# Attention and feed-forward layer on 8 cores: projections in a PSUM bank of their own, one output bank, interleaved preludes and transposes

## The edit

- Q, K and V projections go to a PSUM bank of their own (`fillb`), one unit of 512 columns at a time, in two pieces spread evenly over the main pass. The ring is left to first-pass scores, maximum rows and the output projection of slab 0.
- Both heads of a pair write one output bank (`ops`), one after the other; VectorE copies a finished head to SBUF (`n0`), and GpSimd multiplies by the reciprocal for both heads at once.
- Layer norm, projections and first pass of group 0 are interleaved with its own main pass, a quarter of the sequence at a time; VectorE applies the norm for the first sequence, and GpSimd clears the buffers.
- The weights of a group are loaded one group earlier.
- Output projection, residual and second layer norm: slab 0's 8 tiles run inside attention groups 8 to 15, the other 24 tiles run in slab 0's w1/w2 layer, one after each output block from the third on, and the rows go through `xn2_hbm` to be transposed by DMA at the start of the h1 layer.
- The w3 output of one block of 128 columns is transposed right after the next block's matmuls, added into a slab-wide tile and stored.
- The last quarter of the weight casts moves behind the attention stage.

The core of the diff:

```diff
+    def weave(self, g, items, streams):
+        done = [0] * len(streams)
+        spare = len(self.fill)
+        for n, (qc, h, kt) in enumerate(items):
+            self.add("s2", g, qc, h, kt)
+            self.late.append((g, qc, h, kt))
...
+            if pieces:
+                self.add(*pieces.pop(0))
+            elif given < (n + 1) * spare // len(items) and self.fill:
+                unit = self.fill.pop(0)
+                given += 1
+                self.add(*unit, 0)
+                pieces.append(unit + (1,))
+            if len(self.late) > 3:
+                self.value(self.late.pop(0))
...
+        self.add("n0", g, qc, h)
+        self.norms += [("n2", g, qc, h)] + [("n3", g, qc)] * h
...
-    sps = [st.enter_context(nc.psum_tensor(f"sps{k}", [128, 512], F32)).ap() for k in range(2)]
-    ops = [st.enter_context(nc.psum_tensor(f"ops{k}", [128, 512], F32)).ap() for k in range(2)]
+    spair = st.enter_context(nc.psum_tensor("spair", [128, 1024], F32)).ap()
+    opair = st.enter_context(nc.psum_tensor("opair", [128, 1024], F32)).ap()
+    sps = [spair[:, :512], spair[:, 512:]]
+    ops, fillb = opair[:, :512], opair[:, 512:]
...
+    def tiles_after(oc):
+        first = NTC + (oc - 2) * PER
+        return range(max(NTC, first), min(max(NTC, first + PER), NT)) if oc >= 2 else range(0)
... values()
-                t.wait_ge(s_n3, num[("n3",) + before + (h,)])
+                t.wait_ge(s_n0, num["n0", g, qc, 0] if h == 1 else num[("n0",) + before + (1,)])
... normalise()
-        if step == "n1":
+        if step == "n0":
             v.wait_ge(s_av, num["av", g, qc, h, 4 * qc + 3])
-            v.transpose(lt[h][o], ops[h][l]).then_inc(s_n1, 1)
+            v.transpose(lt[o], ops[l]).then_inc(s_n1, 1)
+            if u >= 2 and h == 0:
+                v.wait_ge(s_n3, u - 1)
+            v.tensor_copy(oc_[u % 2][o], ops[o]).then_inc(s_n0, 1)
... GpSimd
+    def scale_out(p, event):
+        p.wait_ge(s_n2, num["n2", g, qc, 1])
+        p.tensor_tensor(out=oT[u % 2], in0=oc_[u % 2], in1=rt, op=ALU.mult).then_inc(s_n3, 1)
... sync program, w1/w2 layer of slab 0
                 e.dma_start(out=wf[nw % 3][:, :4 * NCC * 128].rearrange("p (a n) -> p a n", a=2),
                             in_=w12B[2 * n:2 * n + 2].rearrange("a p n -> p a n")).then_inc(s_wf[nw % 3], 16)
+                if s == 0 and n >= 2:
+                    for oc in (2 * n - 1, 2 * n):
+                        if oc > 2:
+                            for q in tiles_after(oc):
+                                prelude_tile(e, q)
...
+    def prelude_tile(e, q):
+        store_x1(e, q)
+        if q + 2 < NT:
+            load_tile(e, q + 2)
+        e.wait_ge(s_ap, B * NQT + q + 1)
+        e.dma_start(out=xn2_hbm[q * 128:(q + 1) * 128, :], in_=xn2(q)).then_inc(s_xs[q % 2], 16)
... tensor program
+                    if s == 0:
+                        for q in tiles_after(oc):
+                            t.wait_ge(s_ol[q % 2], 16 * (q // 2 + 1))
+                            if q == NTC:
+                                t.wait_ge(s_ex, plan.total["s2"])
+                            else:
+                                t.wait_ge(s_x1, q)
+                            for c in range(4):
+                                proj_piece(t, spair, q, c)
+                    elif oc == 1:
+                        finish_group(t, s * NCC - 1)
...
-                if oc >= 3 and s + 1 < NSW:
-                    proj_tile(t, (s + 1) * NTC + oc - 3)
-            if s + 1 < NSW:
-                for i in range(NCC - 3, NTC):
-                    proj_tile(t, (s + 1) * NTC + i)
-            t.wait_ge(s_ye, (s + 1) * NCC * TH)
-            for i in range(NTC):
-                if q > 0:
-                    t.wait_ge(s_x2, q)
-                for oc in range(NCC):
-                    m = t.transpose(ops[oc // 4][:, oc % 4 * 128: oc % 4 * 128 + 128],
-                                    yT[:, oc * SW + i * 128: oc * SW + i * 128 + 128], identf)
+                if oc >= 1:
+                    finish_group(t, u - 1)
+        finish_group(t, NSW * NCC - 1)
```

More of the change, by code:

```diff
@@ L20, with __init__ @@
 class Plan:
-    def __init__(self, B, T, NHP):
-        NQT, NQC = T // 128, T // 512
+    def __init__(self, B, T, NHP, NTC):
+        NQT, self.NQC = T // 128, T // 512
+        NQC = self.NQC
         G = B * NHP
-        self.events = []
+        self.events, self.late, self.norms, self.fill = [], [], [], []
         for i in range(4):
             self.add("ld", 0, i)
+        for item in self.prepare(0, NQT):
+            self.add(*item)
+        second = self.pass_of(1)
         for qc in range(NQC):
[L34 to L46, removed]
-            side = []
+            side = []
+            if qc + 1 < NQC:
+                side += self.prepare(qc + 1, NQT)
+            if qc == NQC - 1:
+                for c in range(1, NQC):
+                    side += self.qk(1, c) + second[c]
+                for c in range(NQC):
+                    side += self.qk(2, c)
+                for tp in range(NQT // 4):
+                    side += self.v(1, tp)
+            elif qc == NQC - 2:
+                side += self.qk(1, 0) + second[0]
+            self.weave(0, self.main(qc), [side])
+        for g in range(1, G):
+            side, lns = [], []
             if g + 1 < G:
[L49 to L52, removed]
+                for part in self.pass_of(g + 1):
+                    side += part
             if g + 2 < G:
                 for tt in range(NQC):
-                    fill += [("qk", g + 2, tt, c) for c in range(4)]
+                    self.fill += [("q", g + 2, tt), ("k", g + 2, tt)]
             if g // 2 + 1 < G // 2:
@@ L58, in __init__ @@
                 for tp in range(half * (g % 2), half * (g % 2) + half):
[L59 to L68, removed]
-            late = []
[L70 to L86, removed]
+                    self.fill.insert(3 * (tp % half) + 2, ("v", g // 2 + 1, tp))
+            if g < NHP - 1 and B > 1:
+                each = -(-NQT // (NHP - 3))
+                tiles = range((g - 1) * each, min(g * each, NQT))
+                lns = [("ld", 1, i) for i in tiles]
+                for i in tiles:
+                    lns += [("ln", 1, i), ("la", 1, i)]
+            late = []
+            if g >= G - NHP:
+                each = NTC // NHP
+                for i in range((g - G + NHP) * each, (g - G + NHP + 1) * each):
+                    late += [("pl", i), ("pb", i)] + [("pj", i, c) for c in range(4)] + [("pa", i)]
+                late = [None] * len(late) + late
+            items = [x for qc in range(NQC) for x in self.main(qc)]
+            self.weave(g, items, [side, lns, late])
+        while self.late:
+            self.value(self.late.pop(0))
+        for item in self.norms:
             self.add(*item)
@@ L98, in __init__, with main @@
                 holder[k] = e
[L99 to L102, removed]
+                ended[k] = len(self.events) if kind == "pj" else at
+            elif kind == "res":
+                ended[self.slot["pj", e[1], 0]] = at
+            elif kind in ("q", "k", "v") and e[3] == 0:
+                self.before[e] = holder[2]
+                holder[2] = e
         self.total = last
     def add(self, *event):
+        kind = event[0]
         self.events.append(event)
[L107 to L111, removed]
+        if kind in ("q", "k", "v") and event[3] == 1:
+            self.events.append((kind + "e",) + event[1:3])
         if kind == "nt":
             self.events.append(("nr",) + event[1:])
+        if kind == "pj" and event[2] == 3:
+            self.events.append(("res", event[1]))
+    def main(self, qc):
+        return [(qc, h, kt) for h in range(2) for kt in range(4 * qc + 4)]
     def qk(self, g, tt):
-        for c in range(4):
-            self.add("qk", g, tt, c)
+        return [(kind, g, tt, c) for kind in ("q", "k") for c in range(2)]
     def v(self, vg, tp):
-        for c in range(4):
-            self.add("v", vg, tp, c)
+        return [("v", vg, tp, c) for c in range(2)]
     def first_pass(self, g, qc):
@@ L125, in first_pass, with pass_of, prepare @@
         return out + [("nm", g, qc)]
-    def value(self, g, item):
-        qc, h, kt = item
+    def pass_of(self, g):
+        parts = [self.first_pass(g, qc) for qc in range(self.NQC)]
+        for qc in range(self.NQC - 1):
+            parts[qc + 1].insert(2, ("nt", g, qc))
+        parts[-1].append(("nt", g, self.NQC - 1))
+        return parts
+    def prepare(self, qc, NQT):
+        out = []
+        for i in range(4 * qc, 4 * qc + 4):
+            if i + 4 < NQT:
+                out.append(("ld", 0, i + 4))
+            out.append(("ln", 0, i))
+            if i > 4 * qc:
+                out.append(("la", 0, i - 1))
+        out.append(("la", 0, 4 * qc + 3))
+        if qc < 2:
+            out.append(("zero", qc + 1))
```

(168 more changed lines are left out.)

436 lines of the change are left out of this document (218 added, 218 removed).

## The program it belongs to

```python
x = x + attn(layernorm(x))     # 16 heads of 64, causal, T=2048, C=1024; then w_proj, b_proj
x = x + ffn(layernorm(x))
# ffn: h = silu(x@w1.T * s1) * (x@w2.T * s2)      1024 -> 4096
#      h = gelu(h@h1.T * t1); h = gelu(h@h2.T * t2)  4096 -> 4096, twice
#      y = (h@w3.T) * s3                          4096 -> 1024
```

## Where the time went without the edit

| what | us |
|---|---|
| median of 3 runs | 7158.45 |
| the profiled execution's own time | 7158.49 |
| its span in the trace | 7156.9 |
| TensorE (PE) busy | 6319.5 (88%) |
| VectorE (DVE) busy | 1388.4 (19%) |
| ScalarE (ACT) busy | 1483.7 (21%) |
| GpSimd (POOL) busy | 409.7 (6%) |

### One profiled run, no edit

One profiled execution on the slowest core, in us unless ns is written; L12 is line 12 of the kernel. 1 busy time (PEld: TensorE's weight loads), 2 busy tenths in 40 slices (PEclk: granted clock), 3 DMA queues, 4 the chain that ended last, 5 costly groups with the idle time before them and its releaser, 6 DMA issues.

```text
span 7156.9 us, 80571 instructions; the slowest of 8 cores (7111.1 to 7156.9 us)
## 1 busy us (share of the span) xinstructions
PE 6319.5 (88%) x30464; PEld 2862.7 (40%) x30464; DVE 1388.4 (19%) x1814; ACT 1483.7 (21%) x2569; POOL 409.7 (6%) x300
## 2 busy tenths in 40 slices
PE   2666777777699999988999999699999969999998
PEld 1223233333244444434444444344444434444443
DVE  4555556667220000012000000210000012000000
ACT  1344455556211000001110000110000002100000
POOL 3201100000300000030000001100000020000000
PEclk8899899999899999999999999899999989999998
DMA  3374577471322222243222223322222242222222
GB/s 75 54 96 68 91 88 114 85 88 35 119 77 76 75 74 76 77 138 103 77 77 77 76 75 113 125 77 77 77 77 76 101 135 77 77 77 77 77 77 89
DMA packets 192331, 607.80 MB, mean 85 GB/s; under 512 B 79072, under 2 KB 87392, under 8 KB 154592
## 3 DMA queue, kind: packets, MB, share of 16 engines
q1 hardware_dynamic: 164464, 495.63, 20.5%
q0 software_dynamic: 27504, 107.02, 11.0%
HBM read 650.91 MB, written 136.31 MB: 110 GB/s over the span
## 4 chain that ended last, share of the span: by engine, by line
PE 79%; DVE 6%; DMA 6%; issue 4%; POOL 2%; ACT 2%; SPq 0%; DVEq 0%; POOLq 0%; ACTq 0%
PE ring L650 49%; PE ring L631 12%; PE ring L663 6%; DVE pmax L700 4%; DMA oT_scratch<-oT 3%; PE ring L482 3%; PE ring L516 2%; PE sps L544 2%; POOL xn L355 2%; DMA out<-x 2%; PE ops L564 2%; PE ring L500 1%; ACT Pt L841 1%; PE sps L579 1%; PE ring L520 0%
## 5 line engine op out<-in xcount | busy, mean ns | idle before, releaser
L650 PE MATMUL ring<-hT,wf 128*128 128x512 bf16 x8192 | 1768.7, 379 | 4.3 <-DVE hT L773 4.3
L650 PE MATMUL ring<-gT,wf 128*128 128x512 bf16 x8192 | 1768.7, 379 | 3.7 <-ACT gT L866 3.7
L650 PEld LDWEIGHTS ring<-hT,wf 128*128 128x128 bf16 x8192 | 801.3, 98 | 971.8 <-issue 6.2
L650 PEld LDWEIGHTS ring<-gT,wf 128*128 128x128 bf16 x8192 | 801.3, 98 | 971.2 <-issue 5.6
L631 PE MATMUL ring<-xln,wf 128*128 128x512 bf16 x4096 | 892.9, 381 | 53.0 <-DMA wf<-w12B 53.0
L700 DVE TENSOR_REDUCE pmax<-ring 128x2 f32<-128x1024 f32 (+3 forms) x640 | 678.0, 1064 | 631.4 <-PE ring L516 380.2
L841 ACT ACTIVATE Pt<-sps 128x512 bf16<-128x512 f32 (+3 forms) x1280 | 647.8, 533 | 498.3 <-PE sps L547 244.4
L796 DVE TENSOR_TENSOR x<-sps,xb 128x512 f32<-128x512 f32 x64 | 41.2, 686 | 3081.6 <-PE sps L579 3051.4
L631 PEld LDWEIGHTS ring<-xln,wf 128*128 128x128 bf16 x4096 | 402.4, 98 | 543.1 <-issue 65.7
L866 ACT ACTIVATE hT<-ring,h2sv 128x512 bf16<-128x512 f32 x256 | 176.0, 688 | 1596.4 <-PE ring L650 1596.4
L866 ACT ACTIVATE gT<-ring,h1sv 128x512 bf16<-128x512 f32 x256 | 176.0, 688 | 1561.8 <-PE ring L650 1561.7
(11 more groups left out here) (67 smaller groups left out, 2629.6 us busy)
## 6 DMA issues: line engine op xcount, KB each, us to landing
wf<-h1B SPq DMA_DIRECT2D x128, 1024.0 KB, 4.9
wf<-h2B SPq DMA_DIRECT2D x128, 1024.0 KB, 4.9
wf<-w12B SPq DMA_DIRECT2D x64, 1024.0 KB, 4.9
h1B<-h1T POOLq DMA_DIRECT2D x16, 2048.0 KB, 58.8
h2B<-h2T POOLq DMA_DIRECT2D x16, 2048.0 KB, 35.7
wf<-w3B SPq DMA_DIRECT2D x32, 1024.0 KB, 5.3
xa<-x SPq DMA_DIRECT2D x32, 512.0 KB, 7.8
w12B<-w12T POOLq DMA_DIRECT2D x8, 2048.0 KB, 47.2
```

What stands on the lines that cost most here:

```text
L650: m = t.matmul(fb((oc % 2) * 2 + th), wf[nw % 3][:, dc * 128:(dc + 1) * 128], src[:, dc * SW + th * 512: dc * SW + th * 512 + 512], start= ...
```

## Forecast, written ahead of the run

TensorE was taken to bound the kernel, nearly full in the feed-forward slabs and often waiting on a neighbour in attention; 7158 less 225 us in feed-forward and 185 in attention gave 6748 us, range 6630 to 6860.

## On the chip

Faster: a run takes 1.4% less time than it did.

| what | before | after |
|---|---|---|
| time, us | 7158.26 | 7050.87 |
| ratio | | 0.9856, 95% interval 0.9827 to 0.9884 |
| span in the trace, us | 7156.9 | 7049.3 |
| TensorE busy | 6319.5 (88%) | 6362.9 (90%) |
| VectorE, ScalarE, GpSimd busy | 1388.4, 1483.7, 409.7 | 1373.2, 1480.3, 458.9 |

The change saves 107 us in the profiled execution, 1.4% by the ratio, where 410 us were forecast; a change of under 2% had been given a chance of 0.05.

What follows compares the result with a forecast made beforehand.

Steps and rivals of the forecast that it cites:

- The chain of tile and weight load in slab 0: Slab 0's w1/w2 layer: the next weight load issues only after a projected tile is stored; 45 us cost, 12 pairs.
- the merge of group 0: Start of attention: heads start after the first quarter, so the 133.5 us wait for the transposed input falls by about 90.
- the handover of the output bank: Attention: both heads share one bank; each of 128 handovers waits for a transpose and a copy, 1 us each, 128 us.
- shorter waits: Attention: shorter row-maximum waits lift the net saving from at least 130 us to about 185.
- attention sum: Attention: 280 us saved, against 128 for handovers and 0 to 30 for moved projections; about 185 us net booked.
- The gaps between slabs come back: Feed-forward: 235 of 249 us of TensorE idle time return, plus 35 us for clock and the moved first projections.
- Row maxima and weight loads: Attention: reduce waits fall from 196.3 to about 60 us, 135 saved; weights load a group earlier, 55 of 66.0 saved.
- The other side: Handovers at 2.5 us (190 more), clock lost in attention (170), weights starved in slab 0 (80); about 7190 us.

## Afterwards

### Why the prediction was wrong

The forecast was 7158 - 225 in the feed-forward part - 185 in attention = 6748 us, range 6630 to 6860. Measured were 7050.9 us, 303 us more. The direction was right, the size was not. Two steps failed. The chain of tile and weight load in slab 0, booked at 45 us, cost some 195 us. And attention, booked at 185 us of gain, gave none: the merge of group 0 gained 1.5 us instead of 90, the handover of the output bank cost 167 us instead of 128, and the 33 to 63 us added on top for shorter waits stood on nothing.

The main cause of the small gain, and the largest single miss, is the w1/w2 layer of slab 0: it took 503.4 us, where 224.9 us before and 83 us for the moved projections make 308. The change puts bulk weight casts, and small transfers that TensorE waits for, into the same stretch of DMA time. With all casts put back inside attention the layer took 378.6 us, and with the weight loads also issued ahead of the waits for tiles 312.8 us; the kernel then took 6868.8 us, 182 us less. In attention the main cost is the shared output bank: with the value steps spaced at each change of head the kernel took 6942 to 6958 us, about 101 us less. Most of that cost had been booked, though; what the attention sum had wrong beyond it stands in steps 3 and 6.

1. *The gaps between slabs come back (235 of 249 us, and 35 for clock and moved projections).* Right, and a little low. From the first h1 matmul to the end the span fell from 5000.6 to 4689.1 us, and the first w1/w2 matmul came 74.6 us sooner. Less the 83 us of projections that moved into slab 0, that is 303 us against the 270 booked. The granted clock around slab 1's start rose from 0.55 to 1.00, in a stretch (3200 to 3260 us) where TensorE had been busy 22.58 of 60 us and is now busy 58.96. The Trainium skill, "TensorE: Matmul & The Clock Gate", Part 1, says that the clock is gated by how busy the array has recently been; the trace agrees.

2. *The chain of tile and weight load in slab 0 costs 45 us.* The wrong term of the feed-forward sum. The w1/w2 layer took some 195 us more than its own work and the moved projections, and the casts moved out (125 us) and the queue's order changed (66 us) took 191 us of that away. The prediction saw the queue's order and priced it at 3 to 4 us a pair. It left out that a quarter of the casts had moved into this very layer, though the diff shows it. They took 56.7% of the DMA engines' time from 1850 to 2170 us; a tile's 256 KB load took 20.5 us, against 4.2 without casts, and single DMA issues on the sync queue to as much as 19.5 us. Once the casts were done the pairs of blocks in the chain came about 27 us apart, against 20.7 us of matmuls (two times 6.9 and 3.47), so the queue's order cost 6 to 7 us a pair by itself, twice what was booked. The Trainium skill, "DMA: Bandwidth & Descriptors", Queues, rings and completion order, says that a DMA engine takes turns between its queues packet by packet, from which one would expect that a short transfer has no precedence over a long cast. The trace agrees with that, with 20.5 us for the load beside the casts and 4.2 without; it doesn't show the turns themselves.

3. *Group 0's merge shortens the wait for the transposed input by 90 us.* Wrong, and at 90 us the largest miss in attention. The wait was 133.5 us before and 132.0 after, and by 400 us 88 exponentials had run instead of 108, although the first ran at 106 us instead of 243. Before, VectorE's clearing of buffers delayed the first norm; after, that is gone, but merging let the casts of group 0 start at 30.1 us, and one transposing transfer took 40.81 us beside them. With these first casts held back to group 1 and the merge kept, the first projection started at 46 us instead of 81 and the kernel took 7024.8 us, 26 us less. And the merge itself is worth nothing that could be measured: with the merge undone and the casts thereby later, the kernel took 25 to 43 us less, and the projections of the later quarters start 41 to 52 us apart in either arrangement, each waiting for a transposition.

4. *Row maxima and weight loads: 135 and 55 us saved.* Right as waits: 196.3 to 58.6 us and 66.0 us to none.

5. *The handover of the output bank costs 128 us.* Right in kind, but the wait was 166.6 us, 1.3 us for each of 128, 30% above the 128 booked. Holding the next head's value steps back for two score steps took 141 us of it away and ended attention 134 us sooner on the profiled core.

6. *The attention sum.* The terms gave 280 less 128 less 0 to 30 us, that is 122 to 152, and 185 were booked on the strength of "shorter waits". Nothing in the rows carried that addition: the shorter row-maximum waits were in the 280 already, so part of them was counted twice. Measured was none: the last exponential started at 1840.0 us before and 1841.5 us after. With the waits as measured the sum is 1.5 for the transposed input + 66 for weights + 138 for the reduce - 167 for the output bank - 0 to 30 for the moved projections, that is 9 to 39 us. What took the rest is shown in part. By 1700 us the profiled core of the changed kernel was ahead, with 1151 exponentials against 1102, but from 1700 to 1842 us it ran 130 against 178, at a granted clock of 0.80 against 0.98. In that stretch its last three casts of the attention stage were in flight, where the kernel before had issued its last ones at 1489 us, and one store of attention output, 2.5 to 3.3 us at its median, stood in the chain of waits for 30.7 to 46.8 us on every core. Behind it, on the profiled core, VectorE waited 19.7 us for GpSimd, and TensorE 14.2 us for the copy of VectorE. What this store is worth no run here shows: none moved those casts alone. From 1000 to 1700 us the granted clock also fell from 1.00 to 0.97, and TensorE was busy 571 us against 552 with 3213 matmuls recorded against 3281.

7. *The other side: 2.5 us a handover (190 us more), lost clock in attention (170), starved weights (80), in sum about 7190 us.* Its third part came true and was still too small: the layer cost 150 us above the 45 booked, not 80. The handover cost 1.3 us, not 2.5. What the clock cost was not measured by itself. That the sum lay nearer to the measured time than the forecast did is in part luck.

With all casts in attention, the weight loads ahead of the tile waits, the value steps spaced, and group 0's layer norm and projections again ahead of its main pass, the kernel took 6680.6 us, 478 us less than before. The gaps that the prediction meant to close were there; the change closed those of the feed-forward part and opened others.

### What to carry to other kernels

When work moves into a stage, list everything that moves there with it, bulk background transfers above all, and price each small transfer by what a load takes in a stretch where the DMA engines are busy, not by its median over the kernel. Have an in-order queue issue the next large load before it waits for anything that this load doesn't need. Where two producers share one PSUM bank, put other work between the last write of one and the first of the next: here two steps of delay removed 141 of 166.6 us of waiting without a byte of memory.

### What was not expected of the hardware

- A DMA issue on the sync queue, 0.3 to 0.6 us at its quickest, took up to 19.5 us while casts filled the DMA engines. The queue stood in the issue, and what came behind it, weight loads included, waited.
- A DMA transpose whose median was 3.8 us took 40.81 us with two casts of 2 MB in flight.
- A store of 128 KB whose median was 2.5 to 3.3 us took 30.7 to 46.8 us on the eight cores with three casts of 2 MB in flight.
- The gains of removing separate waits did not eat into one another: 370 us for all four together against 308 to 346 for the four measured singly or one upon another.
